# Own half of the gate and the scans ahead of the prefix, the carried state as an extra pass of the temporal gate

**Trace summary.** The page is one execution under the profiler, slowest core; times in us unless marked ns, Lnnn a source line. Parts: engine busy times, 40 slices in busy tenths (PEclk is TensorE's granted clock), DMA queues, the critical chain, the costliest instruction groups (busy, mean ns, idle before and its releaser), DMA issues.

```text
span 441.6 us, 5068 instructions; the slowest of 8 cores (435.7 to 441.6 us)
## 1 busy us (share of the span) xinstructions
PE 407.9 (92%) x1990; PEld 343.5 (78%) x1990; DVE 332.5 (75%) x498; ACT 151.5 (34%) x213; POOL 96.4 (22%) x73
## 2 busy tenths in 40 slices
PE   6975999965679997999999999999999999999997
PEld 5854888865579996788888888888888888888886
DVE  3699948999867989994848583778485845888975
ACT  2554364332466741422222242314040524140400
POOL 1434806668342865000000000000000000010000
PEclk9798799987689999999999999999999999999999
DMA  6991022000310000332222222252222222162002
GB/s 122 292 317 65 8 91 96 1 0 4 133 56 0 1 1 1 138 147 96 96 96 96 95 96 95 95 191 95 96 95 96 96 95 95 30 256 96 0 0 97
DMA packets 8236, 39.52 MB, mean 89 GB/s; under 512 B 1170, under 2 KB 1554, under 8 KB 4116
## 3 DMA queue, kind: packets, MB, share of 16 engines
q1 hardware_dynamic: 6820, 29.74, 20.0%
q0 software_dynamic: 1392, 9.44, 6.0%
HBM read 38.14 MB, written 1.05 MB: 89 GB/s over the span
## 4 chain that ended last, share of the span: by engine, by line
PE 68%; DVE 20%; ACT 3%; DMA 2%; POOL 2%; SPq 2%; issue 2%; DVEq 0%; ACTq 0%
PE psum L161 22%; PE psum L162 21%; PE psum L163 21%; DMA raw<-in_wg 2%; DVE x_prefix L1075 2%; DVE trace L1075 2%; DVE x_prefix L1061 2%; POOL w_lo L717 2%; DVE a_lo L1221 2%; DVE trace L1061 1%; DVE trace L1085 1%; SPq L452 1%; DVE soma L892 1%; DVE ctx_edge L919 1%; DVE last_state L1079 1%
## 5 line engine op out<-in xcount | busy, mean ns | idle before, releaser
L161 PE MATMUL psum<-a_hi,w_hi 128*128 128x512 f32 (+4 forms) x572 | 213.6, 373 | 24.1 <-issue 6.8
L162 PE MATMUL psum<-a_lo,w_hi 128*128 128x512 f32 (+4 forms) x572 | 211.0, 369 | 0.0
L163 PE MATMUL psum<-a_hi,w_lo 128*128 128x512 f32 (+4 forms) x572 | 210.3, 368 | 0.0
L161 PEld LDWEIGHTS psum<-a_hi,w_hi 128*128 128x128 f32 x572 | 111.8, 196 | 43.9 <-issue 7.2
L163 PEld LDWEIGHTS psum<-a_hi,w_lo 128*128 128x128 f32 x572 | 111.7, 195 | 17.7
L162 PEld LDWEIGHTS psum<-a_lo,w_hi 128*128 128x128 f32 x572 | 111.9, 196 | 17.0
L1248 DVE SCALAR_TENSOR_TENSOR a_lo<-psum,a_hi 128x512 fp32r<-128x512 f32 x48 | 32.7, 689 | 59.0 <-ACT a_hi L696 59.0
L696 ACT ACTIVATE a_hi<-psum 128x512 fp32r<-128x512 f32 x48 | 28.3, 597 | 139.1 <-PE psum L163 139.1
L488 ACT ACTIVATE w_hi<-raw 128x2048 fp32r<-128x2048 f32 x27 | 51.5, 1909 | 15.2 <-DMA raw<-in_wi,row_at 7.3
L1253 DVE TENSOR_TENSOR w_lo<-raw,w_hi 128x2048 fp32r<-128x2048 f32 x21 | 47.9, 2282 | 0.0
L734 POOL DMA_INDIRECT raw<-in_wi,row_at x4 | 3.9, 970 | 165.7 <-DVE x_prefix L1262 165.7
(11 more groups left out here) (233 smaller groups left out, 418.5 us busy)
## 6 DMA issues: line engine op xcount, KB each, us to landing
raw<-in_swi SPq DMA_DIRECT2D x8, 1024.0 KB, 4.8
raw<-in_swo SPq DMA_DIRECT2D x8, 1024.0 KB, 4.8
raw<-in_g SPq DMA_DIRECT2D x3, 1024.0 KB, 4.8
x_prefix<-in_xp SPq DMA_DIRECT2D x4, 256.0 KB, 8.7
raw<-in_wg SPq DMA_DIRECT2D x4, 256.0 KB, 8.4
raw<-in_wg SPq DMA_DIRECT2D x1, 1024.0 KB, 12.7
x<-in_xo SPq DMA_DIRECT2D x1, 1024.0 KB, 14.7
trace<-in_xt SPq DMA_DIRECT2D x1, 1024.0 KB, 14.8
```

Of the source, the lines that this page charges most:

```text
L161: pe.matmul(out, w_hi, x_hi, start=start, stop=False)
L162: pe.matmul(out, w_hi, x_lo, start=False, stop=False)
L163: return pe.matmul(out, w_lo, x_hi, start=False, stop=stop)
```

**Timings so far.**

| | before |
|---|---|
| median of 3 runs | 442.63 us (441.96 to 443.51) |
| profiled execution, its own time | 443.43 us |
| its span, slowest core | 441.6 us (cores: 435.7 to 441.6 us) |
| TensorE (PE) busy | 407.9 us, 92% of the span |
| TensorE weight loads (PEld) busy | 343.5 us, 78% |
| VectorE (DVE) busy | 332.5 us, 75% |
| ScalarE (ACT) busy | 151.5 us, 34% |
| GpSimd (POOL) busy | 96.4 us, 22% |
| mean granted TensorE clock, all cores | 0.957 to 0.973 |

**Computes.**

```python
ctx = causal_ema(x, tau_ctx)                      # h = alpha * h + x, over the tokens, from 0
gate_in = concatenate([x, ctx], axis=-1)
wg = sigmoid(gate_in @ Wg.T + bg)
gated = x * wg
h1 = gelu(x @ Wn1.T + bn1)
mod = 0.5 + sigmoid(h1 @ Wn2.T + bn2)             # D values per token
traces = [causal_ema(gated * mod[..., n:n+1], tau_raws[n]) for n in range(D)]
temporal = einsum('dbtc,dc->btc', traces, softmax(blend, axis=0))
gate = sigmoid(temporal @ Wtemp.T + btemp)
soma = gelu(x @ Wsoma.T + bsoma)
out = (soma * gate) @ Wout.T
x = x + layer_norm(out) * gamma + beta
# then three more residual layers: a subject's 512x512 product, a stencil over
# both axes, and three MLPs of 512-2048-512 mixed by a softmax gate
```

**Modification.** The order of the first 130 us is turned round. The loads bring own tokens, gate weights and prefix tokens chunk by chunk; prefix tokens with the tokens on the partitions (`xt`) come later. TensorE makes the own gate first and the prefix gate, the products with Wsoma and the carry sums after it. The scans start from zero and not from the carried state. What the carried state adds to own token t of trace n is alpha_n^(t+1) times that state, a product of rank 4; it goes into the temporal gate as extra matmuls: the state times Wtemp in one group of eight matmuls (`s_rows`), split in high and low, and a matmul per block with the powers of alpha (`decay_rows`), made by a scan on VectorE (`decay_powers`). For this the last chunk of the temporal products waits for `rows_lo`. The gating of the prefix, its weights and the row means of Wout run on VectorE between the scans. GpSimd splits Wsoma and Wtemp in four pieces each, and Wout and W1 only behind `t_lo_ex`. The last states are kept in PSUM. PSUM banks are dealt out anew throughout. The product with Wout for the first half goes by output chunk.

The core of the diff:

```diff
 
-H1_BANK = 0
-PRE_BANK = (1, 2, 3, 4)
-MOD_PRE_BANK, CARRY_BANK = 5, 4
-MOD_BANK = (0, 5, 6, 7)
-DECAY_BANK = MOD_BANK[D - 1]
-WG_BANK = (1, 2, 3)
-
-
-SOMA_BANK = ((4, 2, 3, 1), (4, 4, 2, 2))
-TEMP_BANK = ((3, 1, 4, 2), (0, 5, 6, 7))
-OUT_BANK = ((3, 1, 4, 2), (0, 0, 5, 5))
-MEAN_BANK = (6, 7)
+H1_BANK = (4, 6)
+MOD_BANK = (4, 5, 6, 7)
+MODS = (0, 1, 3, 2)
+MOD_PRE_BANK = 0
+PRE_ORDER = (1, 0, 2, 3)
+STATE_BANK = MOD_BANK[D - 1]
+CARRY_BANK = ROW_BANK = PRE_ORDER[-1]
+
...
+SOMA_BANK = ((1, 0, 2, 4), (5, 5, 6, 6))
+TEMP_BANK = ((5, 6, 7, 3), (1, 0, 2, 4))
+OUT_BANK = ((5, 6, 7, 3), (1, 1, 0, 0))
...
         for k in range(K):
+            sp.dma_start(x[:, k, OWN], d["xo"][:, k, :]).then_inc(xo_loaded[k], 16)
+            sp.dma_start(raw_of(WGX)[:, k, :], d["wg"][0][:, k, :]).then_inc(wgx_loaded[k], 16)
             sp.dma_start(x_prefix[:, k, 0:NT], d["xp"][:, k, :]).then_inc(xp_loaded[k], 16)
-            sp.dma_start(raw_of(WGX)[:, k, :], d["wg"][0][:, k, :]).then_inc(wgx_loaded[k], 16)
         sp.dma_start(wn1, d["wn1"].rearrange("p k h -> p (k h)")).then_inc(wn1_loaded, 16)
         load(RAW_AT[WGC])
-        sp.dma_start(x[:, :, OWN], d["xo"]).then_inc(xo_loaded, 16)
-        sp.dma_start(labels[:, :], d["labels"]).then_inc(labels_loaded, 16)
+        sp.dma_start(identity[:, :], d["identity"]).then_inc(identity_loaded, 16)
+        load(RAW_AT[SOMA])
+        load(RAW_AT[TEMP])
+        sp.wait_ge(co_lo_done, K)
+        sp.wait_ge(edge_context, 1)
         sp.dma_start(gated_prefix[:, :, 0:E], d["xt"]).then_inc(tokens_loaded, 16)
-        sp.dma_start(identity[:, :], d["identity"]).then_inc(identity_loaded, 16)
-        for r in range(RAW_AT[SOMA], RAW_AT[wi_tile(0)]):
-            load(r)
-
-        for r in range(RAW_AT[wi_tile(0)], len(RAW)):
+        for r in range(RAW_AT[OUT], len(RAW)):
             load(r)
...
+            act.wait_ge(wgx_loaded[k], 16)
+            act.activation(w(WGX)[0][:, k, :], raw_of(WGX)[:, k, :], ACT.Copy).then_inc(wgx_hi_done, 1)
             act.wait_ge(xp_loaded[k], 16)
             act.activation(xp_hi[:, k, 0:NT], x_prefix[:, k, 0:NT], ACT.Copy).then_inc(xp_hi_done, 1)
-            act.wait_ge(wgx_loaded[k], 16)
-            act.activation(w(WGX)[0][:, k, :], raw_of(WGX)[:, k, :], ACT.Copy).then_inc(wgx_hi_done, 1)
-
-        for k in range(K):
-            act.wait_ge(cp_done, k + 1)
-            act.activation(cp_hi[:, k, 0:LAST], ctx_p[:, k, 0:LAST], ACT.Copy).then_inc(cp_hi_done, 1)
-        wait_raw(act, WGC)
-        for k in range(K):
-            act.activation(w(WGC)[0][:, k, :], raw_of(WGC)[:, k, :], ACT.Copy).then_inc(wgc_hi_done, 1)
+        load_table(ACT.Gelu, 0)
+        own_context_hi(0)
+        own_context_hi(1)
+        context_weights_hi(0)
+        context_weights_hi(1)
+        h1_part(0)
+        own_context_hi(2)
+        own_context_hi(3)
+        context_weights_hi(2)
+        context_weights_hi(3)
+        h1_part(1)
         act.wait_ge(extras_x, 1)
-        act.wait_ge(xo_loaded, 16)
-        act.activation(xo_hi[:], x[:, :, 0:W], ACT.Copy).then_inc(xo_hi_done, 1)
-        load_table(ACT.Gelu, 0)
-        act.wait_ge(co_done, K)
-        act.wait_ge(bias_added, 1)
-        act.activation(co_hi[:, :, 0:NT], ctx_o[:, :, 0:NT], ACT.Copy).then_inc(co_hi_done, 1)
-        h1_part(0)
-        act.wait_ge(edge_context, 1)
-        act.activation(cp_hi[:, :, LAST:LAST + 1], ctx_p[:, :, LAST:LAST + 1], ACT.Copy).then_inc(edge_hi, 1)
-        h1_part(1)
...
+        sigmoid_wg(0)
+        act_settled()
+        act.wait_ge(bg_split, 1)
+        for n in (D - 1,) + tuple(range(D - 1)):
+            act.activation(last_mod[:, :] if n == D - 1 else psum[:, MOD_BANK[n], :], psum[:, MOD_BANK[n], :], ACT.Identity,
+                           bias=half[:, 0:1]).then_inc(mod_done, 1)
+        prefix_context_hi(0)
+        prefix_context_hi(1)
+        sigmoid_wg(1)
+        prefix_context_hi(2)
+        prefix_context_hi(3)
+        sigmoid_wg(2)
         weight_hi(SOMA)
 
         act.wait_ge(mod_pre_in, 1)
         act.activation(flat(mod_prefix[:]), flat(mod_prefix[:]), ACT.Sigmoid).then_inc(mod_pre_done, 1)
-        for i in range(BLOCKS):
-            act.wait_ge(pre_group, i + 1)
-            at = psum[:, PRE_BANK[i], :]
-            act.activation(at, at, ACT.Sigmoid).then_inc(pre_sig, 1)
-
-        for n in range(D):
-            act.wait_ge(mod_group, n + 1)
-            act_chain(act.activation(psum[:, MOD_BANK[n], :], psum[:, MOD_BANK[n], :], ACT.Sigmoid, bias=col("bn2", n)))
...
+
+        sigmoid_wg(3)
+        t_part(0)
+        prefix_sigmoid(0)
         weight_hi(TEMP)
-
+        prefix_sigmoid(1)
+        t_part(1)
         act.wait_ge(centred_mean, 1)
         wait_raw(act, OUT)
         for k in range(K):
             ins = act.activation(raw_of(OUT)[:, k, :], raw_of(OUT)[:, k, :], ACT.Identity, bias=w_mean[:, k:k + 1])
         act_chain(ins)
-        sigmoid_wg(1)
-
...
+            pool.wait_ge(wgc_hi_done, k + 1)
+            pool.tensor_tensor(w(WGC)[1][:, k, :], raw_of(WGC)[:, k, :], f(w(WGC)[0][:, k, :]), ALU.subtract).then_inc(wgc_lo_done, 1)
+
+        def prefix_context_lo(k):
             pool.wait_ge(cp_hi_done, k + 1)
-            pool.tensor_tensor(cp_lo[:, k, 0:LAST], ctx_p[:, k, 0:LAST], f(cp_hi[:, k, 0:LAST]), ALU.subtract).then_inc(cp_lo_done, 1)
-        pool.wait_ge(co_hi_done, 1)
-        pool.tensor_tensor(co_lo[:, :, 0:NT], ctx_o[:, :, 0:NT], f(co_hi[:, :, 0:NT]), ALU.subtract).then_inc(co_lo_done, 1)
+            pool.tensor_tensor(cp_lo[:, k, 0:NT], ctx_p[:, k, 0:NT], f(cp_hi[:, k, 0:NT]), ALU.subtract).then_inc(cp_lo_done, 1)
+
         pool.wait_ge(rows_ready, 1)
         pool.indirect_dma_start(b1[:, :], None, d["b1"], bass.IndirectOffsetOnAxis(ap=row_at[:, 0:1], axis=0))\
             .then_inc(b1_loaded, 16)
         for n in range(SIDES):
             pool.indirect_dma_start(b1_beside[:, n, :], None, d["b1"], bass.IndirectOffsetOnAxis(ap=side_row_at[:, n:n + 1], axis=0))\
                 .then_inc(b1_loaded, 16)
-        weight_lo(SOMA)
-        gather(W1)
-        gate_x(0)
-        weight_lo(TEMP)
+        prefix_context_lo(0)
+        prefix_context_lo(1)
         gate_x(1)
+        prefix_context_lo(2)
+        prefix_context_lo(3)
+        pool.wait_ge(cp_lo_done, K)
         blend(0)
         gate_x(2)
+        weight_lo_by_chunk(SOMA)
+        gather(W1)
         blend(1)
         gate_x(3)
+        weight_lo_by_chunk(TEMP)
         blend(2)
...
@@ -787,6 +838,7 @@
             diagonal = raw_of(W1)[:, k, cols_of(k)]
             pool.tensor_tensor(diagonal, diagonal, identity[:, :], ALU.add).then_inc(residual_added, 1)
         blend(3)
+        pool.wait_ge(t_lo_ex, 1)
...
+        def prefix_context(k):
+            dve.wait_ge(xp_loaded[k], 16)
+            context(ctx_p[:, k, 0:NT], x_prefix[:, k, 0:NT], k, 0.0).then_inc(cp_done, 1)
+
+        weights_lo(0)
+        split_wn2()
+        prefix_context(0)
+        weights_lo(1)
+        powers_of_two()
+        prefix_context(1)
+        weights_lo(2)
+        token_powers()
+        prefix_context(2)
+        weights_lo(3)
+        prefix_context(3)
+        extra_tokens()
+        dve.wait_ge(cp_done, K)
+        chain(dve.tensor_scalar(ctx_start[:, :], ctx_p[:, :, LAST], is_second, None, ALU.mult))
+        settled()
+        for k in range(K):
+            dve.wait_ge(xo_loaded[k], 16)
+            context(ctx_o[:, k, 0:NT], x[:, k, OWN], k, ctx_start[:, k:k + 1]).then_inc(co_done, 1)
+            if k == 0:
+                dve.wait_ge(wn1_loaded, 16)
+                chain(dve.tensor_copy(wn1_hi, wn1))
+                settled()
+                dve.tensor_tensor(wn1_lo, wn1, f(wn1_hi), ALU.subtract).then_inc(wn1_done, 1)
...
+        def sum_rows():
+
+            own = start_state[:].unsqueeze(2)
+            spread = s_rows.rearrange("p k (g c) -> p k g c", c=SQUARE)
+            chain(dve.tensor_copy(spread[:, :, 0:BANDS - 1, 0:D], own.to_broadcast([P, K, BANDS - 1, D])))
+            settled()
+            dve.tensor_tensor(spread[:, :, 0, D:RANK_ROWS], start_state[:], f(spread[:, :, 0, 0:D]), ALU.subtract).then_inc(sums_done, 1)
+
+        def decay_powers():
+
+            dve.wait_ge(same_row_done, 1)
+            chain(dve.tensor_tensor(row_alphas[:, :], same_row[:, 0:D], same_row[:, D:RANK_ROWS], ALU.add))
+            settled()
+            chain(dve.tensor_tensor(row_alphas[:, :], row_alphas[:, :], alpha[:, 1:1 + D], ALU.mult))
+            settled()
+            chain(dve.tensor_reduce(row_alpha[:, :], row_alphas[:, :], AX_X, ALU.add))
+            settled()
+            dve.tensor_tensor_scan(decays, row_alpha[:, 0:1].to_broadcast([P, NT]), no_bias[:, 0:1].to_broadcast([P, NT]), 1.0,
+                                   ALU.mult, ALU.add).then_inc(decays_done, 1)
+
+        def rows_lo():
+
+            dve.wait_ge(decays_hi_done, 1)
```

(231 more changed lines are left out.)

338 lines of the change are left out of this document (161 added, 177 removed).

**After the run.** Faster: a run takes 0.72% less time than it did.

| | before | after |
|---|---|---|
| median (lowest to highest) | 443.07 us (441.96 to 444.21) | 439.94 us (439.47 to 440.51) |
| profiled execution, its own time | 443.43 us | 440.51 us |
| its span | 441.6 us | 438.7 us |
| PE busy | 407.9 us | 408.5 us |
| DVE busy | 332.5 us | 331.3 us |

The ratio of after to before is 0.9928, with a 95% interval of 0.9911 to 0.9945. The change makes the kernel 3.1 us faster, and the forecast was 16.4.

The account below looks back on a forecast made before the run. The prediction took VectorE, and TensorE only until about 90 us, to bound the first 130 us, and TensorE the stages behind. Its terms, 22 - 7 + 7.4 - 6, made 16.4 us less: 426 us, range 417 to 435.

Parts of the forecast that it names:

- the term for what comes behind the scans: Behind the scans: carried states, rows, powers, side weights, `rows_lo` and splits of Wout and W1 lose about 6 us.
- The head start: Ahead of the scans: with the own gate first, VectorE's first multiplication comes at about 46 us, 22 us earlier.
- The work added between the scans: In the scan chain: four prefix multiplications, prefix weights and row means of Wout add about 7 us.
- The collisions in front of the last temporal tokens: There GpSimd splits held a copy (3.48 us) and an addition (5.03); without splits about 7.4 us come back.
- the way to the other side: Behind the scans: splits hold up `rows_lo`'s small operations, TensorE ends them late, gain eaten at 445 us; slower 0.04.
- the lead unchanged: In the stages behind the new chain: they start earlier by the same time and stay bound by TensorE.

**Why the prediction was wrong.**

The forecast was 426 us, 16.4 us less, and the kernel took 439.94 us against 443.07. The direction was right; the size was not. The step that failed is the term for what comes behind the scans. There three splits on GpSimd held VectorE's short operations and a copy stood late in ScalarE's queue, so that TensorE waited 8.2 us; with the splits cut to 8 of 2048 columns and the copy put first the kernel took 6.8 us less. A second cause lay ahead of it, carry sums that came late and at half the clock, and had no term in the forecast; with the last block of the prefix gated earlier the kernel took 5.5 us less.

- **The head start held.** The forecast had VectorE's first multiplication ahead of the scans at about 46 us, 22 us earlier. It was at 46.20, and at 67.97 before: 21.8 us.
- **The work added between the scans held, and luck came on top.** About 7 us were forecast for the gating of the prefix, its weights and the row means. Put on VectorE's time line they were 6.6 us. The stretch grew by only 1.5 us, for reasons that the forecast had no term for: 2.1 us of carried states left it (they come later now), the first four multiplications took 3.4 us and not 5.6 (one of them took 3.58 us before, beside a split on GpSimd), and each four scans took 4.55 us and not 4.8. So the scans ended 20.2 us earlier than before.
- **The collisions in front of the last temporal tokens went as forecast, but a wait took their place.** 7.4 us were forecast as given back there. A copy of 3.48 us fell to 0.17 and an addition of 5.03 us to 0.68. Still the way from the end of the scans to the last low part of the temporal tokens took 13.3 us, and 11.5 before. The forecast had no term for TensorE there, since it took TensorE to be no bound. But the last block of the prefix was now gated behind the last scans: TensorE ran dry for 3.4 us, came back at half the granted clock (0.50 from 87 to 99 us), took 1.86 us for eight carry matmuls that take 0.96 at the full clock, and VectorE waited 6.9 us for the sums. The lead at the last temporal tokens was 18.4 us, where the forecast's terms make 22 - 7 + 7.4 = 22.4. With that block gated ahead of the last scans, and nothing else changed, the kernel took 434.43 us (ratio to the kernel before 0.9804, against 0.9928 for the change as made), 5.5 us less. The run doesn't tell the wait from the lower clock.
- **The main cause is the term behind the scans, forecast as 6 us and measured as 13.4.** From the last low part of the temporal tokens to the first temporal gate it is 7.3 us before (117.28 to 124.62) and 20.8 after (98.84 to 119.59). In this stretch three operations of VectorE were held for 12.4 us in all by splits of 4.6 and 9.03 us on GpSimd, and what they held stood in front of the low part of the rows that the extra pass needs. TensorE stood still for 8.2 us until that came at 118.2 us. The splits had been put off to this stretch by the change; the forecast named this as the way to the other side and gave it too little.
- **Which of two instructions starts first decides how much of it a core pays.** On four of the eight cores a two-element operation of VectorE started 0.1 to 0.7 us ahead of the double split and was not held; there TensorE waited 3.1 to 3.6 us, and the stretch took 16.0 to 16.4 us. On the other four it started within 0.02 us of the split, and the stretch took 20.7 to 20.8 us. The time is that of the slowest core.
- **Two queues held the same place.** With the three splits cut to 8 of 2048 columns TensorE's wait for the extra pass fell only to 3.2 us and the time to 437.13, since ScalarE's copy of the rows stood behind two high parts and beta. With the copy ahead of them and the splits as they are, the time was 439.17, no different, since the splits then held the mixing products for 5.16 us. With both it was 433.24. Neither edit alone shows what the pair is worth, 6.8 us. From the last low part to the first standard deviation behind it took 22.2 us in the kernel before, 37.3 in the kernel after and 28.5 with both edits (slowest cores). So 8.8 us of the 15.1 lost there are the wait and what follows from it; the other 6.3 remain with both edits, about what the forecast had for the whole.
- **The last 1.7 us of the lead** were lost between the first temporal gate and the first standard deviation, where the forecast had the lead unchanged. This part took 14.9 us before and 16.6 after, though a mixing product held for 3.3 us before was free now. The products of the first three chunks for the other blocks were queued behind the same wait and ran after it, at first with a granted clock of 0.64 (118.3 to 125 us). With the splits cut and the rows' copy first the wait was 0.4 us and this part took 11.4 us. How much of it is the order and how much the clock was not tried.
- **The sum.** 4.0 us less lead at the last temporal tokens, 7.4 us more lost behind them and the 1.7 us make the 13.1 us between the forecast 16.4 and the 3.3 of the trace. With the splits cut, the rows' copy first and the last prefix block gated early the kernel took 425.43 us. This is near the forecast but not a confirmation of it: that kernel leaves work out, and the kernel before with its splits cut took 432.97 too, so that about 10 us of it are no merit of the new order.

The Trainium skill, SBUF — State Buffer, Who interferes with whom, says of VectorE and GpSimd, where they contend for their shared port pair, that the one that issues first has it for its whole instruction and the other "fully blocks". The traces agree: operations of 0.16 to 0.7 us took 3.89, 4.63 and 4.94 us, each until a split ended, and with the splits cut to 8 columns none of the kind was left.

**What to carry to other kernels.**

A head start moves what comes behind it onto each other: work out the new times of every engine in the stretch behind, above all of long GpSimd operations beside short VectorE ones, and of a copy that waits its turn in ScalarE's queue. When a step is put between the pieces of a long chain (here the last gating behind the last scans), look at who waits for it: TensorE lost 3.4 us waiting and then worked at half the clock for 12. When two queues hold the same result, take both holds away in one run before you judge either. Where the metric is the slowest core, read the same wait on all cores: here it was 3 us on half of them and over 8 on the others.

**What the runs showed that was not expected.**

- Three GpSimd splits cost the kernel before about 10 us (432.97 against 443.75 us without and with them), though GpSimd is busy for only 22% of its span.
- The splits of one kernel held a copy, an addition and a mixing product, those of the other a sum of four elements a partition, a side bias and a low part. It is not the size of the operation that counts: a two-element operation took 4.63 us.
- At half the clock TensorE stayed for about 12 us (0.50 from 87 to 99 us), though its records have it busy all that time: until 95 us with carry matmuls of 16 columns among products of 260, then with products of 256 alone. Nor did it need a wait to fall. With the last prefix block gated early TensorE was busy without a gap, and the clock was still at 0.50 from 90 to 93 us, behind the carry sums.
- Cutting the same splits gave about 10 us in the kernel before and only about 3 in the kernel after, though the time held on VectorE was larger in the latter (12.4 us against 10.6 on the slowest cores), because another queue ended at nearly the same place: with ScalarE's copy put first, cutting them gave 6.2 us (0.9913 less 0.9774).
